# Reading layer 0's weights as strided stationaries instead of packing them first

**Profile.** One profiled execution on the slowest core, in us unless ns is written; L12 is line 12 of the kernel. 1 busy time (PEld: TensorE's weight loads), 2 busy tenths in 40 slices (PEclk: granted clock), 3 DMA queues, 4 the chain that ended last, 5 costly groups with the idle time before them and its releaser, 6 DMA issues.

```text
span 87.4 us, 1725 instructions
## 1 busy us (share of the span) xinstructions
PE 83.9 (96%) x580; PEld 82.8 (95%) x580; DVE 53.0 (61%) x207; ACT 35.0 (40%) x100; POOL 23.8 (27%) x52
## 2 busy tenths in 40 slices
PE   6999999999999999999999999999999999999970
PEld 6989999999999999999999999999999999999960
DVE  0064889465657963248499377559549479618730
ACT  5083886928235721331243140407131316024340
POOL 7999012898850022504000200400110200000000
PEclk9999999999999999999999999999999999999999
DMA  3899999971450099900007503030003003000333
GB/s 26 344 286 376 405 398 379 283 244 48 126 140 1 4 317 214 168 14 0 0 0 143 218 8 120 4 120 0 0 0 128 0 4 120 0 0 0 120 120 120
DMA packets 7031, 10.92 MB, mean 125 GB/s; under 512 B 744, under 2 KB 4328, under 8 KB 7022
## 3 DMA queue, kind: packets, MB, share of 16 engines
q1 hardware_dynamic: 6878, 10.68, 38.9%
q10 hardware_dynamic: 144, 0.13, 0.4%
HBM read 7.70 MB, written 2.10 MB: 112 GB/s over the span
## 4 chain that ended last, share of the span: by engine, by line
PE 96%; DVE 0%; issue 0%
PE acc L408 48%; PE layer L511 10%; PE layer L408 7%; PE acc L467 5%; PE bank_x_u L626 4%; PE acc L486 4%; PE bank_x_u L408 3%; PE layer L441 3%; PE acc L578 2%; PE layer L611 1%; PE layer L396 1%; PE bank_x_u L450 1%; PE bank_gated L441 1%; PE bank_gated L396 1%; PE acc L584 1%; PE acc L477 1%
## 5 line engine op out<-in xcount | busy, mean ns | idle before, releaser
L408 PE MATMUL acc<-m_b,x_t 128*128 128x408 f32 x84 | 17.7, 354 | 0.0
L408 PEld LDWEIGHTS acc<-m_b,x_t 128*128 128x128 f32 x84 | 15.1, 188 | 0.0
L408 PE MATMUL acc<-m_a,x_t 128*128 128x256 f32 x84 | 12.1, 284 | 0.0
L408 PEld LDWEIGHTS acc<-m_a,x_t 128*128 128x128 f32 x84 | 11.1, 189 | 0.1
L906 DVE TENSOR_TENSOR cat_w_s<-cat_w_n,cat_w_s 128x512 fp32r<-128x512 f32 (+2 forms) x11 | 6.3, 595 | 6.6 <-ACT cat_w_s L753 6.6
L511 PE MATMUL layer<-m,x_t 128*128 128x168 f32 x64 | 10.3, 306 | 0.0
L342 POOL CAST m_b<-lora_g 128x64 fp32r<-128x64 f32 x8 | 2.2, 271 | 28.9 <-PE acc L408 28.9
L511 PEld LDWEIGHTS layer<-m,x_t 128*128 128x128 f32 x64 | 9.4, 190 | 0.1
L753 ACT ACTIVATE x_t<-x_f 128x512 fp32r<-128x512 f32 x8 | 5.1, 632 | 8.4 <-DVE x_f L996 8.2
L408 PE MATMUL acc<-cat_w_s 128*128 128x392 f32 (+1 forms) x48 | 8.2, 316 | 0.0
L753 ACT ACTIVATE cat_w_s<-cat_w_n 128x512 fp32r<-128x512 f32 (+2 forms) x11 | 5.5, 547 | 5.0 <-DMA cat_w_n<-in_cat_w_dram 5.0
(11 more groups left out here) (123 smaller groups left out, 165.5 us busy)
## 6 DMA issues: line engine op xcount, KB each, us to landing
x_t<-in_x_turned_dram SPq DMA_DIRECT2D x4, 512.0 KB, 4.4
cat_w_n<-in_cat_w_dram SPq DMA_DIRECT2D x4, 452.0 KB, 4.9
out_dram<-y SPq DMA_DIRECT2D x7, 256.0 KB, 2.0
w_cat_n<-in_w_cat_dram SPq DMA_DIRECT2D x4, 340.5 KB, 7.6
g_stack<-g SPq DMA_DIRECT2D x3, 196.0 KB, 4.5
cat_w_n<-in_cat_w_dram SPq DMA_DIRECT2D x1, 512.0 KB, 9.0
lora_a_g<-in_lora_a_dram SPq DMA_DIRECT2D x8, 64.0 KB, 2.0
exp_b_n<-in_exp_b_dram SPq DMA_DIRECT2D x1, 512.0 KB, 7.9
```

The costliest lines, as they stand in the source:

```text
L408: last = pe.matmul(dst, left[a], right[b], start=start and n == 0, stop=stop and n == 2, skip_group_check=True)
```

**Timings so far.**

- median of 3 runs: 88.69 us (88.67 to 88.91)
- profiled execution: 89.14 us, its span 87.4 us
- TensorE busy (PE): 83.9 us, 96% of the span, 580 matmul records
- weight loads (PEld): 82.8 us, 95%
- VectorE, ScalarE, GpSimd busy: 53.0, 35.0, 23.8 us
- granted TensorE clock: full in all of the 40 slices of the span
- chain that ended last: PE 96%, of it L441 (`multiply_w0`) 4% in two entries

**Task.**

```python
x = x + _L0_ffn_ref(_L0_cond_ref(x, L0_cond_weight, L0_cond_bias, L0_cond_lora_A, L0_cond_lora_B, itok_B_0_4), ...)
x = x + _L1_ffn_ref(_L1_cond_ref(x, itok_B_0_15, L1_cond_W, L1_cond_lora_A, L1_cond_lora_B), ...)

# _L0_cond_ref
base = einsum('bsi,oi->bso', input, weight) + bias          # weight: 512 x 512
# _L0_ffn_ref: only these products of layer 0's output are needed
logits = einsum('bsd,ed->bse', x, route_w)                  # 8 experts
h = einsum('bsd,erd->bser', x, A)                           # 8 x 16 columns
```

**Modification.** The stationary of `multiply_w0` becomes a view of `w0_cat0_n` with a step of four elements (16 bytes). The tile `w0_packed`, its two semaphores and the eight copies, four on ScalarE and four on VectorE, are gone. TensorE waits for the transfer of chunk k instead of for the copies. The order of all else is the same.

```diff
-        w0_packed = sb("w0_packed", [P, KC, KC, P])
...
-        w0_low_packed, w0_high_packed = (sem(n) for n in ("w0_low_packed", "w0_high_packed"))
...
                 side0 = w0_cat0_n[:, k, D:D + SIDE]
-                pe.wait_ge(w0_low_packed, k + 1)
+                left0 = w0_cat0_n[:, k, 0:D].rearrange("p (d c) -> p c d", c=KC)
+                pe.wait_ge(w0_cat0_in[k], 16)
                 for c in range(KC):
-                    if c == KC // 2:
-                        pe.wait_ge(w0_high_packed, k + 1)
                     last_one = c == KC - 1
                     bank = banks[BANK_OF[F_M0_LAST if last_one else F_M0]]
                     at = 0 if last_one else c * SIDE
-                    last = pe.matmul(bank[:, at:at + SIDE], w0_packed[:, k, c, :], side0,
+                    last = pe.matmul(bank[:, at:at + SIDE], left0[:, c, :], side0,
                                      start=k == 0 and at == 0, stop=k == KC - 1, skip_group_check=True)
...
# ScalarE
-            def pack_w0(k):
-                act.wait_ge(w0_cat0_in[k], 16)
-                copy(w0_packed[:, k, 0:KC // 2, :],
-                     w0_cat0_n[:, k, 0:D].rearrange("p (d c) -> p c d", c=KC)[:, 0:KC // 2, :]).then_inc(w0_low_packed, 1)
...
-            for k in range(KC):
-                pack_w0(k)
             act.wait_ge(w1_rest_in, 16)
...
# VectorE
-            def pack_w0(k):
-                dve.wait_ge(w0_cat0_in[k], 16)
-                dve.tensor_copy(w0_packed[:, k, KC // 2:KC, :],
-                                w0_cat0_n[:, k, 0:D].rearrange("p (d c) -> p c d", c=KC)[:, KC // 2:KC, :]
-                                ).then_inc(w0_high_packed, 1)
...
-            pack_w0(0)
             low_w1(BASES_AT, slice(0, KC, 2), NB, NCAT)
-            for k in range(1, KC):
-                pack_w0(k)
             dve.wait_ge(const_step, 6)
```

**Outcome.** Slower: a run takes 4.1% more time than it did.

The changed kernel takes 92.91 us (median of 4 runs, 92.41 to 93.34) against 88.80 us in the same comparison (median of 4, 88.67 to 89.58), so the medians differ by 4.1 us. The ratio on record, which is not the quotient of these medians, is 1.041, 95% interval 1.035 to 1.047, that is 3.1 to 4.2 us more. The profiled execution (92.82 us) has a span of 91.0 us, 3.6 us longer than the 87.4 us of before; the profiled execution of before was itself 0.3 us above its median, so the spans differ by less than the medians. The mean granted TensorE clock was 0.998, and PEclk on the page is at full in all 40 slices.

What follows compares the result with a forecast made beforehand. The prediction took TensorE to bound the kernel from about 1 us to its last matmul. Removing the copies counted about 0 us and slower strided weight loads 1.5 us, giving 90.2 us, range 88.5 to 92.8 us.

Steps and rivals of the forecast that it cites:

- That removing the copies is worth nothing: Packing copies on ScalarE and VectorE: nobody waits for them, so their removal is worth about 0 us on the path.
- a short stall on the copies: TensorE's wait on the packing copies, too short to show as idle, goes away: 88.4 us; faster was given 0.06.
- That the delay passes to the end: TensorE after the changed matmuls: no later slack, so whatever the strided loads cost passes to the end.
- The size of the strided load: The 32 weight loads: twice the 85 ns bound, 170 ns instead of 115 ns spacing, 1.8 us; central case 1.5 us.
- dear case: The 32 weight loads at ScalarE's 1.02 ns on each of 128 columns, all exposed: 32 x 131 ns = 4.2 us.
- How much of the load is exposed: The 32 weight loads: a longer load that still fits behind the matmul before it costs nothing; all exposed, 4.2 us.

**Why the time rose by more than was forecast.**

**The cause.** The kernel became about 4% slower (92.91 us against 88.80) because a float32 weight load of 128 elements that stand 16 bytes apart took 330 ns in its record instead of 189, and the matmuls came every 233 ns instead of every 115. There are 32 such records: 32 x 118 ns = 3.8 us, and the stretch of these matmuls grew from 3.71 to 7.41 us, which is all of the 3.6 us by which the profiled span grew. With the same tile, the copies gone and only the step removed, the loads took 189 ns, the stretch 3.71 us, and the kernel 1.003 times the time of before (0.9988 to 1.0072).

**That removing the copies is worth nothing: right.** The forecast argued from TensorE's only idle time, 0.8 us at the start, that nobody waited for the packing. In the run with dense stationaries and no copies, everything from the first of these matmuls to the end of the span took 3.71 + 71.28 us, against 3.71 + 71.26 us with the copies. ScalarE and VectorE were freed of some 4 us of work, and TensorE got nothing from it. Nor was there a short stall on the copies that went away with them, the case that the forecast had named for a gain.

**That the delay passes to the end: right.** TensorE has no slack behind these matmuls. Of the 3.70 us by which they grew nothing was caught up; what stands behind them took 71.37 us instead of 71.26.

**The size of the strided load: the step that failed.** The forecast took 85 ns, the distance between two matmul starts, as a bound for a dense load, doubled it to 170 ns, and so got a spacing of at most 170 ns and 1.8 us, then went a little below that, to 1.5 us and a total of 90.2 us. The measured spacing is 233 ns, and the cost 3.70 us. The 85 ns were no bound on a load: the weight loads of those same two matmuls and of the next one stand further apart in the trace of before.

```profile
22.42 0.31 PEld L401 LDWEIGHTS layer<-ident_r,u 128*128 128x128 f32 x2
22.65 0.42 PEld L408 LDWEIGHTS acc<-cat_w_s 128*128 128x128 f32 x3
```

Two loads take 22.65 - 22.42 = 0.23 us, 115 ns each. Twice that would be 230 ns, close to the measured 233; that a strided load takes twice a dense one in general, no run shows.

The trace of before also had a strided read with the same step: ScalarE's packing copy took 662 ns for 256 elements against 400 ns for a contiguous copy of as many, 1.02 ns more for each element (the whole copy 1.66 times as long, not quite the "about twice" of the forecast). That rate on 128 columns is 131 ns; the load record grew by 141 ns and the spacing by 118. The forecast had this as its dear case, 4.2 us, and gave it too little weight. Its range ended at 92.8 us, just below the 92.9 us that this case makes of 88.7 us, and the median was 92.91 us. That the total fits so well is in part luck, as the matmuls themselves grew by 3.70 us and not by 4.2.

**How much of the load is exposed.** The forecast left open whether a longer load would hide under the matmul before it. It runs at the same time, but is longer: with strided stationaries and 256 moving columns instead of 136, the records still came every 234 ns. Dense float32 matmuls came every 115 ns with 136 columns and every 213 ns with 256, so even these are too short to cover a strided load. From these two spacings (98 ns for 120 columns) an estimate is that some 280 columns would cover it; no run put so many behind a strided load.

**Which steps are slow.** Elements next to each other loaded in 189 ns, 8 bytes apart in 198 ns, 16 bytes apart in 330 ns, 32 bytes apart in 337 ns. The cost sets in between 8 and 16 bytes and hardly grows beyond; 12 bytes was not tried.

The Trainium skill, page "Advanced Engine Details and Errata", section "Memory Cachelines", says that SBUF, the memory on the chip from which the weights are read, has lines of 16 bytes and that at least two hits on a line are needed to absorb the latency of the memory. The trace agrees: at 8 bytes two neighbours share a line and the load costs 9 ns more, at 16 bytes each has its own and it costs 141 ns more. That the lines are the reason is the page's account; the runs show only where the cost begins.

**What to carry to other kernels.**

Before taking a packing copy away, ask which engine is going to pay for the stride: here some 4 us of copies on engines that nobody waited for spared TensorE 3.7 us on the path that sets the end. Where the trace has another engine's read with the same step, price the strided load by that read's additional time for each element (here 4.2 us against 3.7 measured), and let the range hold the case in which all of it shows. Read the price of a load from the starts of the loads and not from those of two matmuls, and a spacing from inside a group of like records. A step of two float32 elements (8 bytes) cost 9 ns a load where one of four cost 141, so a layout whose neighbours stand 8 bytes apart would be the first to look at; no run here has one that gives the right products.

**What the runs showed of the hardware that was not expected.**

- A strided load of 128 float32 columns sets a pace of 233 ns a record, whether the matmul has 136 or 256 moving columns (1.86 and 1.87 us for eight records).
- How much of a strided load shows depends on the matmul's columns: records came every 233 ns with 136 and with 256 columns, where dense ones came every 115 and every 213 ns, so with 256 columns only some 20 ns of it remain.
- The price of the step is not gradual: +9 ns a load at 8 bytes, +141 ns at 16, +148 ns at 32.
- ScalarE's additional time for the same step, 1.02 ns an element, is near TensorE's 1.10 ns (141 ns / 128).
